# Shared network's second layer: paired high and low weights in one matmul

## The diff under test

High and low weights lie side by side in one tile. For each chunk one matmul of 384 columns multiplies the high activations with both, into the two halves of a PSUM bank, and a second one adds low times high to the first half. VectorE adds the second half, scaled, to the residual rows, waits, and then adds the first half as before.

```diff
-    ws2_hi = sb("ws2_hi", [P, HK, EMB], F32R)
-    ws2_lo = sb("ws2_lo", [P, HK, EMB], F32R)
+    ws2_pair = sb("ws2_pair", [P, HK, 2, EMB], F32R)
+    ws2_hi, ws2_lo = ws2_pair[:, :, 0, :], ws2_pair[:, :, 1, :]
...
                 for c in range(HK):
                     if s == 0:
                         pe.wait_ge(hs_lo_ready, HK * h + c + 1)
-                    for i, (h_part, w_part) in enumerate(((hs_hi, ws2_hi), (hs_hi, ws2_lo), (hs_lo, ws2_hi))):
-                        m = pe.matmul(psum[:, 3 + HS * half + s, 0:EMB], h_part[:, c, P * s:P * s + P], w_part[:, c, :],
-                                      start=(c == 0 and i == 0), stop=(c == HK - 1 and i == 2))
+                    t = slice(P * s, P * s + P)
+                    bank = psum[:, 3 + HS * half + s, :]
+                    pe.matmul(bank[:, 0:2 * EMB], hs_hi[:, c, t], ws2_pair[:, c].rearrange("p a n -> p (a n)"),
+                              start=(c == 0), stop=False)
+                    m = pe.matmul(bank[:, 0:EMB], hs_lo[:, c, t], ws2_pair[:, c, 0], start=False, stop=(c == HK - 1))
                 m.then_inc(ys_done, 1)
...
             for s in range(HS):
                 dve.wait_ge(ys_done, HS * h + s + 1)
+                dve.scalar_tensor_tensor(h2_in[:, s, :], psum[:, 3 + HS * half + s, EMB:2 * EMB], 0.1 * TOPK, h2_in[:, s, :], ALU.mult, ALU.add)\
+                   .then_inc(half_added, 1)
+                dve.wait_ge(half_added, HS * h + s + 1)
                 dve.scalar_tensor_tensor(out_rows[:, s, :], psum[:, 3 + HS * half + s, 0:EMB], 0.1 * TOPK, h2_in[:, s, :], ALU.mult, ALU.add)\
                    .then_inc(shared_ready, 1)
```

More of the change, by code:

```diff
@@ L1330, in experts @@
     x_hi, x_lo, hs_done, hs_hi_ready, hs_lo_ready = sem("x_hi"), sem("x_lo"), sem("hs_done"), sem("hs_hi_ready"), sem("hs_lo_ready")
+    half_added = sem("half_added")
     ys_done, h2_plus, shared_ready, out_stored = sem("ys_done"), sem("h2_plus"), sem("shared_ready"), sem("out_stored")
@@ L1562, in _ @@
         act.wait_ge(shared_in, SHARED_LOADS)
-        act.activation(ws2_hi[:], ws2_raw, ACT.Copy).then_inc(shared_hi, 1)
+        act.activation(ws2_hi, ws2_raw, ACT.Copy).then_inc(shared_hi, 1)
         groups(act, group)
@@ L1758, in _ @@
         dve.wait_ge(shared_hi, 4)
-        dve.tensor_tensor(ws2_lo[:], ws2_raw, ws2_hi[:].bitcast(F32), ALU.subtract).then_inc(shared_lo, 1)
+        dve.tensor_tensor(ws2_lo, ws2_raw, ws2_hi.bitcast(F32), ALU.subtract).then_inc(shared_lo, 1)
         hs_lo_out(0, 0)
```

## The program it belongs to

```python
xf = x.reshape(-1, Dx)                    # 4096 tokens x 192
...                                       # top-2 gates of 8 experts
h = jax.nn.relu(jnp.einsum('td,ehd->teh', xf, W1) + b1)
y = jnp.einsum('teh,edh->ted', h, W2) + b2
moe = jnp.einsum('te,ted->td', gates, y)
sh = jax.nn.relu(xf @ sW1.T + sb1) @ sW2.T + sb2   # 192 -> 768 -> 192
out = moe + 0.1 * K * sh
```

## The kernel as it stood

| what | value |
|---|---|
| time, median of 3 runs | 1011.51 us (1008.01 to 1011.75) |
| the profiled execution, first to last instruction | 1011.0 us |
| TensorE matmul (PE) busy | 901.5 us (89%) |
| VectorE (DVE) busy | 593.9 us (59%) |
| ScalarE (ACT) busy | 485.1 us (48%) |
| GpSimd (POOL) busy | 325.4 us (32%) |
| share of the chain that ended last, second layer's matmuls (line 1631) | 3% of the span |
| share of that chain, `product` (line 114) | 18% of the span |

### Its profile

How to read it: one execution, slowest core, us unless ns; L and a number is a source line. 1 busy time by engine, 2 the same in 40 slices (tenths; PEclk the granted TensorE clock), 3 DMA queues, 4 the chain that set the end, 5 groups by cost and what they waited for, 6 DMA issues and landing times. The chain is left out here.

```text
span 1011.0 us, 20038 instructions
## 1 busy us (share of the span) xinstructions
PE 901.5 (89%) x5990; PEld 830.5 (82%) x5991; DVE 593.9 (59%) x1216; ACT 485.1 (48%) x997; POOL 325.4 (32%) x415
## 2 busy tenths in 40 slices
PE   5888999999999999986848899968999999999993
PEld 3667888788788878875747899968999999999993
DVE  3777678686767768674428777743444444444341
ACT  4554363544535463542233455524555555555551
POOL 3012130311213020221210577702444454544453
PEclk9998999999999999998769999978999999999997
DMA  8630030201103030200134477851333333333332
GB/s 282 274 105 1 1 111 0 93 16 39 70 0 109 0 109 0 78 16 17 32 123 144 155 228 232 263 172 25 52 48 56 49 47 51 47 51 55 47 47 23
DMA packets 56648, 82.57 MB, mean 82 GB/s; under 512 B 10411, under 2 KB 45836, under 8 KB 55564
## 3 DMA queue, kind: packets, MB, share of 16 engines
q1 hardware_dynamic: 41164, 63.46, 19.6%
q0 software_dynamic: 15456, 18.75, 10.7%
HBM read 55.58 MB, written 31.41 MB: 86 GB/s over the span
## 5 line engine op out<-in xcount | busy, mean ns | idle before, releaser
L1512 POOL DMA_INDIRECT out<-y_slot,tokens x78 | 126.6, 1623 | 101.8 <-ACT y_slot L1584 68.5
L1687 PE MATMUL psum<-w_sb,h_t 128*128 x936 | 158.4, 327 | 0.0
L1687 PEld LDWEIGHTS psum<-w_sb,h_t 128*128 128x128 f32 x936 | 151.2, 191 | 0.0
L114 PE MATMUL psum<-x_t_hi,ws_hi 128*128 128x256 f32 x330 | 102.4, 310 | 23.4 <-DVE hs_lo L1731 7.8
L114 PE MATMUL psum<-x_t_rest,ws_rest 97*128 97x256 f32 x330 | 95.9, 291 | 0.0
L114 PE MATMUL psum<-x_t_hi,ws_lo 128*128 128x256 f32 x330 | 95.7, 290 | 0.0
L114 PE MATMUL psum<-x_t_lo,ws_hi 128*128 128x256 f32 x330 | 95.6, 290 | 0.0
L114 PE MATMUL psum<-x_t_both,ws_both 128*128 128x256 f32 x330 | 95.5, 289 | 0.0
L114 PEld LDWEIGHTS psum<-x_t_hi,ws_hi 128*128 128x128 f32 x330 | 65.7, 199 | 25.5 <-issue 16.2
L399 POOL TENSOR_TENSOR coef<-coef,minus_half 128x4 f32<-128x4 f32 x8 | 8.2, 1021 | 242.3 <-DVE coef L1077 242.3
L1859 DVE TENSOR_SCALAR h_t<-psum 128x512 f32<-128x512 f32 x39 | 27.0, 692 | 85.2 <-PE psum L114 85.2
(11 more groups left out here) (260 smaller groups left out, 2478.1 us busy)
## 6 DMA issues: line engine op xcount, KB each, us to landing
w_sb<-patches SPq DMA_DIRECT2D x7, 1536.0 KB, 6.9
h_t<-w SPq DMA_DIRECT2D x24, 384.0 KB
slot_rows<-pad_rows SPq DMA_DIRECT2D x1, 7760.0 KB
routing<-slot_rows SPq DMA_DIRECT2D x40, 194.0 KB, 2.7
w_sb<-w POOLq DMA_DIRECT2D x8, 576.0 KB, 6.3
h_of_groups<-h SPq DMA_DIRECT2D x8, 384.0 KB, 2.5
w_sb<-x SPq DMA_DIRECT2D x8, 384.0 KB, 3.0
h_t<-h_of_groups SPq DMA_DIRECT2D x16, 192.0 KB, 3.7
```

Of the source, the lines that this page charges most:

```text
L114: m = pe.matmul(out, stationary[i], moving[i], start=(i == 0), stop=(i == 4))
L1512: pool.indirect_dma_start(out=d["out"], out_offset=bass.IndirectOffsetOnAxis(ap=tokens[:, j:j + 1], axis=0), in_=y_slot[:, j, 1, :], in_of ...
L1687: m = pe.matmul(psum[:, 5 + j, 0:EMB], h_t[:, par, c, P * j:P * j + P], w2[:, bass.ds(e, 1), c, :].rearrange("p a n -> p (a n)"), start=(c ...
```

## Forecast, written ahead of the run

The prediction took TensorE to set the pace in the shared network's steady part, VectorE and transfers outside it. A 2.5 us gain there against 3 us lost outside (+3 - 2.5) gave 1012 us, range 1006.5 to 1017.

## Measured

Run time went up by 0.92%.

The changed kernel takes 1017.22 us (median of 11 runs, 1013.87 to 1020.92). The kernel before, run beside it, takes 1007.41 us (11 runs, 1001.79 to 1012.18), some 4 us less than the three runs that the prediction started from. The ratio is 1.0092, 95% interval 1.0072 to 1.0113: slower by about 0.9%.

The account below looks back on a forecast made before the run.

Parts of the forecast that it names:

- the gain on TensorE: Second layer in the steady shared network: 24 matmuls instead of 36 take 3.49 us per half group, not 4.00; 4 us at most.
- the bound of 0.18: Second layer: a 384-column matmul takes at most 1.5 times the 120 ns of a 256-column one, 180 ns.
- the step from busy time to slack: Steady stretch, 584 to 643 us: VectorE, busy 45.00 of 59.00 us, fits about 5.5 us of additions; 2.5 us gain remains.
- the stretches outside: Before 584 and after 643 us: additions and waits cost 0.8 us per half group, about 5 us, some hidden, counted 3.
- The other side that was named: Additions stay wholly on VectorE's chain, delaying dispatch, transfers and experts; steady part gains nothing: 1017 us; chance of slower 0.16.

## Looking back

### Why the prediction was wrong

**The main cause.** The change made the kernel slower, by 0.92%, because it puts two more additions with their waits, 0.78 us per half group, into VectorE's queue. This queue is part of a circle that already took nearly as long as TensorE's work. The circle runs from the first low part of a half group over a freed PSUM bank, ten matmuls, ScalarE and VectorE's splits and additions to the next first low part. With 0.78 us more it takes up to 8.38 us where TensorE needs 7.01, and it sets the pace: nine half groups of the steady stretch, from ScalarE's sixth rounding of a half group's activations to its fifteenth, took 74.31 us, where they took 68.45 before. With the added operations taken out of the changed kernel the nine took 66.02 us and the kernel 1006.96 us, 3 us less than the kernel before beside it. With the additions put into the kernel before and its matmuls left alone they took 73.61 us and the kernel 1015.18 us, 5.2 us more. With an unrelated 0.95 us operation of the same queue left out of the changed kernel in every second half group, the time fell from 1016.09 to 1009.44 us. In the profiles the shared network's stage took 158.2 to 160.3 us in the three executions with the additions and all else in place, and 151.7 to 153.7 us in the others just named and in the kernel before.

Two ends stay open. By ratio the additions on the narrow matmuls cost 0.38%, and the change 0.92%, or 0.72% when it was run again; the difference isn't explained by the pace, 8.18 against 8.26 us per half group. And no run shows what another order of VectorE's queue would give: with the additions moved behind the next half group's low parts the changed kernel took 1030.35 us, because stores and the loads behind them then started later.

**Right in sum: the gain on TensorE.** The prediction put the matmuls of one half group's second layer at 3.49 us instead of 4.00, from the rows of narrow and wide matmuls. It is 3.41 us: a wide matmul and a narrow one together take 0.284 us, where three narrow ones took 0.333. The two terms missed in opposite ways: from start to start a wide matmul takes about 0.20 us, over the bound of 0.18, and the narrow one behind it 0.09 instead of 0.111. The Trainium skill says, on the page "TensorE: Matmul & The Clock Gate", section "Back-to-back issue gap", that in a stream of weight loads and matmuls the spacing is set by both together. The traces agree in that a narrow matmul of 192 columns took 111 ns and one of 256 columns only 120, so the spacing didn't go by columns alone.

**Wrong: the step from busy time to slack.** The prediction read VectorE's 45.00 busy microseconds of 59.00 as room for two more additions per half group, and left a net gain of 2.5 us in the steady stretch. This is the step that failed. It did see that the additions come just when the next half group needs VectorE, but priced this at 1.5 us (4 less 2.5), some 0.2 us per half group; taking them out of the changed kernel gave back 8.29 us over nine half groups (74.31 - 66.02), 0.92 us each. So the stretch lost: nine half groups became 5.9 us longer (74.31 - 68.45). The five in which VectorE makes two splits of expert weights, 0.95 us each, carry 4.0 us of it. The four with one split carry 1.9, most of it in two: one of 8.33 us, in which ScalarE waited 0.6 us for a load of activations, and one of 8.40 us, in which TensorE's clock fell.

VectorE's idle time was not slack. It sat mostly where VectorE waited for ScalarE, ahead of low parts, and in every second half group not where the additions went. The waits from 584 to 643 us (engine, line, released by: us in total, times, longest) show where it was and what became of TensorE. Before:

```profile
DVE hs_lo L1731 <- ACT hs_hi L1533: 6.9, 32, 0.5
DVE x_t_lo L1724 <- ACT x_t_rest L1527: 4.7, 8, 0.6
PE psum L114 <- DVE hs_lo L1731: 1.0, 1, 1.0
```

After:

```profile
PE psum L114 <- DVE hs_lo L1734: 7.1, 7, 1.8
```

TensorE's wait for low parts grew from 1.0 to 7.1 us, while VectorE was busy 45.59 of 59.00 us. The signs stood in the trace before:

```profile
598.22 0.62 DVE L1741 SCALAR_TENSOR_TENSOR h_t<-psum,h_t 128x192 f32<-128x192 f32 x2 [0.22 <-DVE h_t L1736]
598.76 1.64 DVE L1731 SCALAR_TENSOR_TENSOR hs_lo<-psum,hs_hi 128x256 fp32r<-128x256 f32 x4
605.79 0.42 DVE L1731 SCALAR_TENSOR_TENSOR hs_lo<-psum,hs_hi 128x256 fp32r<-128x256 f32 x1 [0.52 <-ACT hs_hi L1533]
```

In every second half group VectorE went from the output additions to the first low part without a pause (598.22 to 598.76 us), though TensorE was fully busy; in the others it waited 0.3 to 0.5 us for ScalarE there. On the page "Perfetto Trace Analysis", section "Optimizing Scalar/DVE Operations", the Trainium skill speaks of a VectorE that isn't saturated and yet causes bubbles on other engines. The trace after agrees: busy 77% (45.59 / 59.00), and TensorE waits.

**Sized too high: the stretches outside.** The prediction gave 3 us to the half groups where VectorE leads, four before 584 us and two or three after 643; by 584 us ScalarE had rounded the activations of six. From the start of the shared network to the sixth rounding of activations the stage became 2.2 us longer (577.95 - 519.76 = 58.2 against 578.23 - 522.22 = 56.0). From the fifteenth rounding to the first product of the experts it became 1.4 us shorter (27.8 against 29.2). Transfers end both parts. The other profiles point the same way: the first part took 57.6 us with the additions on narrow matmuls, 57.9 in the changed kernel run again and 56.2 with the additions taken out, and the last part 26.9, 26.6 and 29.7. So 2.2 + 5.9 - 1.4 = 6.7 us, the growth of the stage but for rounding, and the parts outside gave 0.8 us of it instead of 3.

**The other side that was named: right in time, by luck.** The prediction named as its strongest opposite that the additions stay on VectorE's chain and delay the dispatch and the experts while the steady part gains nothing, with 1017 us. The time is this, 1017.22 us, but the mechanism isn't. Counted from the start of the shared network, the dispatch of rows to the experts began 1.9 us later (564.34 - 519.76 = 44.6 us, against 564.88 - 522.22 = 42.7), and the steady part didn't merely gain nothing but carries most of the loss. The absolute time also has a low base: the kernel before was at 1007.41 us in 11 runs, not at 1011.51, so the loss is 9.8 us and not 5.7.

### What to carry to other kernels

Before an engine gets more work, follow its queue once around: from one of its operations over what this releases on the other engines back to the next operation of the same kind. If that circle is as long as the bottleneck's period, the engine has no slack, whatever its busy share says. Here 0.78 us put into it made such half groups 0.77 us longer (7.60 to 8.37), and one that had room 0.02 us (7.60 to 7.62). Work taken from TensorE is worth having only down to the length of that circle; here even the free saving of 0.59 us showed in every second half group alone.

### What the runs showed of the hardware

TensorE's granted clock fell in the changed kernel. From 634 to 640 us it was 0.72 in the mean, and six wide matmuls there took 0.52 to 0.57 us instead of 0.36. The level of 1.00 is 2.4 GHz, and the lower one 1.2 GHz. Just before, TensorE had been idle for 1.77 us, waiting for a low part:

```profile
633.52 0.39 PE L114 MATMUL psum<-x_t_hi,ws_hi 128*128 128x256 f32 x1 [1.77 <-DVE hs_lo L1734]
```

```profile
634.00:640.00 6.00, 6.00 (x35) 6.00 (x34) 4.31 (x11) 2.41 (x6) 4.65 (x5) 0.72 0.88 273
```

That half group took 8.40 us (635.49 to 643.89), though it holds one weight split only; such a half group took 7.62 us where nothing held it up. The repeated profile of the changed kernel shows the same (0.79 from 634 to 642 us). It is a small second cost, some 0.8 us. That the wait made the clock fall isn't shown. The same kernel had waited as long 49 us earlier, and its clock stayed at 1.00 from 584.5 to 592 us:

```profile
584.55 0.39 PE L114 MATMUL psum<-x_t_hi,ws_hi 128*128 128x256 f32 x1 [1.77 <-DVE hs_lo L1734]
```

With the additions on narrow matmuls TensorE waited 1.63 and 1.40 us, and the clock stayed at 1.00 from 584 to 643 us too.
